# First tile of a split-precision matmul: two half passes kept for four of sixteen k-tiles, and the pair matrix filled on VectorE

### What is the reference?

```python
gram = jnp.einsum('bnd,bmd->bnm', x, x)          # x: 2048 x 32 x 64
pairs = gram[:, _IU, _JU]                        # the 496 pairs i < j
flat = x.reshape(x.shape[0], -1)                 # 2048 x 2048
h = _batchnorm(jax.nn.relu(flat @ W1 + b1), g1, beta1)   # 1024 wide
h = _batchnorm(jax.nn.relu(h @ W2 + b2), g2, beta2)      # 512 wide
hof = h @ W3 + b3                                        # 64 wide
inter = jnp.concatenate([hof, pairs], axis=1)
return inter @ Wc + bc                                   # 2048 x 1
```

### What does the change do?

The first tile takes its first four k-tiles in two half passes of 256 columns and the other twelve in one pass of 512 columns. x of the first tile is loaded in five pieces instead of six (two halves of the first four k-tiles, then four k-tiles at a time) and in another order among the W1 tiles; x of the second tile is loaded in two pieces by features. The pair matrix is filled on VectorE, two rows to an instruction, instead of row by row on GpSimd. The first two W1 tiles of the second tile's set are converted during the first tile. The diff, cut to its core:

```diff
+V_B = TILES
+HALF_K = HL_SLOTS
+COLS = (slice(0, HB), slice(HB, NT))
+PARTS = tuple((k, k + 4) for k in range(0, KT, 4))
+X_SP = {0: 0, 3: 1, 4: 2, 7: 3, 9: 4}
+W_WITH = {4: (7,), 5: (8,), 6: (9,), 7: (10, 11), 8: (12, 13), 9: (14, 15)}
+TURN_WITH = {4: (6, 7), 5: (8,), 6: (9, 10), 7: (11,), 8: (12, 13), 9: (14, 15)}
+FILL_WITH = {10: range(0, 16, 2), 11: range(16, NF - 1, 2)}
+C_AT = KT - 4
+PAR_AT = KT - 3
+X1_LEFT_AT, X1_RIGHT_AT = 8, 12
...
-        def load_part(eng, half, part, quarters):
-
-            lo, hi = PARTS[part]
+        def load_part(eng, piece, quarters):
+
+            lo, hi = PARTS[max(piece - 1, 0)]
+            groups = HALVES[piece] if piece < 2 else slice(0, BLKS)
             wide = 32 * (hi - lo)
             for q in quarters:
-                eng.dma_start(x_raw[32 * q:32 * q + 32, HALVES[half], 32 * lo:32 * hi],
-                              x_v[0, :, HALVES[half], P * lo + q * wide:P * lo + (q + 1) * wide]
-                              ).then_inc(x_part[half][part], 16)
-
-        def load_x(eng, n, quarters, done, groups=slice(0, BLKS), cols=slice(0, NT)):
-
+                eng.dma_start(x_raw[32 * q:32 * q + 32, groups, 32 * lo:32 * hi],
+                              x_v[0, :, groups, P * lo + q * wide:P * lo + (q + 1) * wide]).then_inc(x_part[piece], 16)
...
-            load_w1(0, 0)
-            load_part(sp, 0, 0, (0, 1))
-            for k in range(1, X_PART1_AT):
+            for k in range(KT):
                 load_w1(0, k)
-            load_part(sp, 0, 1, (0, 1))
-            for k in range(X_PART1_AT, X_PART2_AT):
-                load_w1(0, k)
-            load_part(sp, 0, 2, (0, 1))
-            for k in range(X_PART2_AT, KT):
-                load_w1(0, k)
+                if k in X_SP:
+                    load_part(sp, X_SP[k], (0, 1))
                 if k == WC_AT:
                     sp.dma_start(wc_pairs, Wc[HO:HO + NC, :].rearrange("a o -> o a").to_broadcast([P, NC])
                                  ).then_inc(c_loaded, 16)
-            for part in range(len(PARTS)):
-                load_part(sp, 1, part, (0, 1))
...
-            reload_x(sp, 1, 1, (0, 1), x_first, HALVES[0])
+            sp.wait_ge(w_hi, TILES)
             load_w1(1, 0)
             load_w1(1, 1)
-            sp.wait_ge(turned, KT + KT // 2)
-            load_x(sp, 1, (0, 1), x_left, HALVES[1], LEFT)
-            sp.wait_ge(turned, 2 * KT)
-            load_x(sp, 1, (0, 1), x_loaded, HALVES[1], RIGHT)
+            sp.wait_ge(turned, KT // 2)
+            load_x(sp, 1, (0, 1), x_left, LEFT)
+            sp.wait_ge(turned, KT)
+            load_x(sp, 1, (0, 1), x_loaded, RIGHT)
...
-            def fill_c():
-
-                pool.wait_ge(pool_set, 7)
-                pool.wait_ge(c_loaded, 16)
-                at = 0
-                for i in range(NF - 1):
-                    n = NF - 1 - i
-                    pool.tensor_scalar(c_rows_of[:, i, i + 1:NF], wc_pairs[:, at:at + n], row_is[:, i:i + 1], None,
-                                       ALU.mult).then_inc(c_rows, 1)
-                    at += n
+            pool.memset(c_raw[:, :], 0.0).then_inc(pool_set, 1)
...
-            for k in range(KT):
-                hi_of_w1(0, k)
-                if k in (0, 2):
-                    load_part(act, 0, 1 + k // 2, (2, 3))
-                if X_HALF1_AT <= k < X_HALF1_AT + len(PARTS):
-                    load_part(act, 1, k - X_HALF1_AT, (2, 3))
-                hi_of_x(0, k, True, slice(0, HB), first=True)
-            reload_x(act, 1, 1, (2, 3), x_first, HALVES[0])
-            for k in range(KT):
-                hi_of_x(1, k, True, slice(HB, NT))
-                if k == LEFT_AT:
-                    act.wait_ge(turned, KT + KT // 2)
-                    load_x(act, 1, (2, 3), x_left, HALVES[1], LEFT)
-                if k == KT // 2:
-                    act.wait_ge(turned, 2 * KT)
-                    load_x(act, 1, (2, 3), x_loaded, HALVES[1], RIGHT)
-                if k == KT - 2:
-                    act.wait_ge(c_built, 2)
-                    act.copy(c_hl[:, 0, :], c_full[:, :, :].rearrange("p j e -> p (j e)")).then_inc(c_split, 1)
-            for k in range(W_AHEAD):
+            hi_of_w1(0, 0)
+            load_part(act, 1, (2, 3))
+            for k in range(HALF_K):
+                hi_of_half(0, k, turned_a, x_hi_a)
+                if k + 1 < HALF_K:
+                    hi_of_w1(0, k + 1)
+                if k == 1:
+                    load_part(act, 2, (2, 3))
+            for k in range(HALF_K):
+                hi_of_half(1, k, turned, x_hi)
+                if k:
+                    hi_of_w1(0, HALF_K - 1 + k)
+                if k in (1, 3):
+                    load_part(act, 3 + k // 2, (2, 3))
+            for k in range(HALF_K, KT):
+                hi_of_x(0, k, True)
+                for w in W_WITH.get(k, ()):
+                    hi_of_w1(0, w)
+                if k == X1_LEFT_AT:
+                    act.wait_ge(turned, KT // 2)
+                    load_x(act, 1, (2, 3), x_left, LEFT)
+                if k == X1_RIGHT_AT:
+                    act.wait_ge(turned, KT)
+                    load_x(act, 1, (2, 3), x_loaded, RIGHT)
+                if KT - 3 <= k < KT - 1:
+                    hi_of_w1(1, k - KT + 3)
+            act.wait_ge(c_built, 2)
+            act.copy(c_hl[:, 0, :], c_full[:, :, :].rearrange("p j e -> p (j e)")).then_inc(c_split, 1)
+            for k in range(2, W_AHEAD):
...
+            def half_tile(cols, hi_ready, lo_ready, done, first, weights=None):
+
+                for k in range(HALF_K):
+                    pe.wait_ge(hi_ready, k + 1)
+                    pe.wait_ge(lo_ready, k + 1)
+                    if weights is not None:
+                        pe.wait_ge(w_hi, weights * KT + k + 1)
+                        pe.wait_ge(w_lo, weights * KT + k + 1)
+                    for m in range(MT):
+                        wc = slice(m * P, (m + 1) * P)
+                        mm = three(ps[m][:, cols], w_hl[:, k, 0, wc], w_hl[:, k, 1, wc],
+                                   x_hl[:, k, 0, cols], x_hl[:, k, 1, cols], first and k == 0, False)
+                    mm.then_inc(done, 1)
+
+            def tile1(v, pairs=None, weights=None, k_from=0, turn_constants=False):
...
-            tile1(0, cols=slice(0, HB), weights=0, reuse_banks=False)
-
-            tile1(1, cols=slice(HB, NT), reuse_banks=False, turn_constants=True)
-            tile1(2, pairs=0, weights=1)
+            half_tile(COLS[0], x_hi_a, x_lo_a, pe_steps_a, True, weights=0)
+            half_tile(COLS[1], x_hi, x_lo, pe_steps, False)
+            tile1(0, weights=0, k_from=HALF_K, turn_constants=True)
+            tile1(1, pairs=0, weights=1)
...
+            def fill_c(rows):
+
+                if rows.start == 0:
+                    dve.wait_ge(pool_set, 8)
+                    dve.wait_ge(c_loaded, 16)
+                table = c_rows_of.rearrange("p i j -> p (i j)")
+                for i in rows:
+                    n = NF - 1 - i
+                    at = i * (2 * NF - i - 1) // 2
+                    two = min(2, n)
+                    where = table[:, (NF + 1) * i:(NF + 1) * (i + two)].rearrange("p (r c) -> p r c", r=two)[:, :, 1:1 + n]
+                    mask = row_is[:, i:i + two].rearrange("p (r o) -> p r o", o=1).to_broadcast([P, two, n])
+                    dve.tensor_tensor(where, wc_pairs[:, at:at + two * n].rearrange("p (r c) -> p r c", r=two), mask,
+                                      ALU.mult).then_inc(c_rows, 1)
+
             def build_c():
 
                 dve.wait_ge(pool_set, 4)
                 link(dve.tensor_reduce(c_mask[:, :], ident.rearrange("p (i e) -> p e i", e=DK), AX.X, ALU.max))
-                dve.wait_ge(c_rows, NF - 1)
-                link(dve.tensor_reduce(c_raw[:, :], c_rows_of.rearrange("p i j -> p j i"), AX.X, ALU.add))
+                dve.wait_ge(c_rows, NF // 2)
+                link(dve.tensor_reduce(c_raw[:, 1:NF], c_rows_of.rearrange("p i j -> p j i")[:, 1:NF, :], AX.X, ALU.add))
...
+            def turn_first(k, half=None):
+
+                part = PART_OF[k]
+                lo, hi = PARTS[part]
+                if k == lo:
+                    dve.wait_ge(x_part[part + 1 if half is None else half], 64)
+                g = slice(0, BLKS) if half is None else HALVES[half]
+                cols = slice(0, NT) if half is None else COLS[half]
+                dve.transpose(turned_slot(True, k)[:, cols],
+                              x_raw[:, g, 32 * lo:32 * hi].rearrange("p b (a t e) -> p b a t e", t=hi - lo, e=DK)[:, :, :, k - lo, :]
+                              ).then_inc(turned_a if half == 0 else turned, 1)
+
+            def lo_of_half(half, k, ready, done):
+                dve.wait_ge(ready, k + 1)
+                dve.tensor_tensor(x_hl[:, k, 1, COLS[half]], turned_slot(True, k)[:, COLS[half]],
```

(177 more changed lines are left out.)

20 lines of the change are left out of this document (8 added, 12 removed).

### Where does the old version spend its time?

One profiled execution on the slowest core, in us unless ns is written; L12 is line 12 of the kernel. 1 busy time (PEld: TensorE's weight loads), 2 busy tenths in 40 slices (PEclk: granted clock), 3 DMA queues, 4 the chain that ended last, 5 costly groups with the idle time before them and its releaser, 6 DMA issues.

```text
span 491.6 us, 7292 instructions
## 1 busy us (share of the span) xinstructions
PE 484.1 (98%) x2328; PEld 404.7 (82%) x2328; DVE 347.1 (71%) x590; ACT 167.8 (34%) x291; POOL 168.0 (34%) x154
## 2 busy tenths in 40 slices
PE   9999999999999999999999999999999999999996
PEld 9899888888888888888888888888888888888883
DVE  3996797799858986699889825842785474542576
ACT  4642733232222312353324223322433373342321
POOL 5895699954433444577970000000000000000000
PEclk9999999999999999999999999999999999999998
DMA  8999628700690049623930292078013000000000
GB/s 227 318 253 291 206 83 197 164 0 1 130 213 1 0 87 262 185 75 84 264 73 1 49 241 54 0 152 189 0 42 129 16 1 1 0 0 0 1 1 2
DMA packets 31628, 49.06 MB, mean 100 GB/s; under 512 B 2760, under 2 KB 11116, under 8 KB 31600
## 3 DMA queue, kind: packets, MB, share of 16 engines
q1 hardware_dynamic: 20368, 31.94, 26.0%
q10 hardware_dynamic: 11232, 16.78, 14.7%
HBM read 48.70 MB, written 0.01 MB: 99 GB/s over the span
## 4 chain that ended last, share of the span: by engine, by line
PE 92%; DMA 2%; SPq 2%; DVE 2%; ACT 1%; issue 1%; ACTq 0%; DVEq 0%
PE ps L526 29%; PE ps L527 28%; PE ps L528 28%; PE ps L552 3%; PE ps L553 3%; DMA h<-in_L_rec_W_dram 2%; SPq L261 1%; SPq L238 1%; DVE sum_in L891 1%; ACT w_hl L391 1%; ACT x_hl L397 0%; DVE st L853 0%; DVE x_hl L692 0%; PE ps L625 0%; PE ps L604 0%
## 5 line engine op out<-in xcount | busy, mean ns | idle before, releaser
L526 PE MATMUL ps<-x_hl,w_hl 128*128 128x512 f32 (+1 forms) x576 | 212.3, 369 | 1.9 <-DVE x_hl L692 0.9
L527 PE MATMUL ps<-x_hl,w_hl 128*128 128x512 f32 (+1 forms) x576 | 211.7, 368 | 0.0
L528 PE MATMUL ps<-x_hl,w_hl 128*128 128x512 f32 (+1 forms) x576 | 210.8, 366 | 0.0
L526 PEld LDWEIGHTS ps<-x_hl,w_hl 128*128 128x128 f32 x576 | 108.4, 188 | 21.9 <-issue 1.5
L528 PEld LDWEIGHTS ps<-x_hl,w_hl 128*128 128x128 f32 x576 | 108.6, 189 | 18.6
L527 PEld LDWEIGHTS ps<-x_hl,w_hl 128*128 128x128 f32 x576 | 108.5, 188 | 17.5
L397 ACT CAST x_hl<-xT 128x512 fp32r<-128x512 f32 (+1 forms) x96 | 55.9, 585 | 152.7 <-PE ps L528 79.1
L692 DVE TENSOR_TENSOR x_hl<-xT,x_hl 128x512 fp32r<-128x512 f32 (+1 forms) x96 | 69.7, 728 | 48.4 <-ACT x_hl L397 46.3
L353 POOL TENSOR_TENSOR w_hl<-h,w_hl 128x512 fp32r<-128x512 f32 x48 | 69.5, 1460 | 17.9 <-ACT w_hl L391 16.7
L692 DVE TENSOR_TENSOR x_hl<-h,x_hl 128x512 fp32r<-128x512 f32 (+1 forms) x48 | 41.1, 858 | 31.4 <-ACT x_hl L397 30.0
L359 POOL TENSOR_TENSOR xT<-xT,x_hl 128x512 f32<-128x512 f32 x32 | 43.5, 1358 | 38.1 <-DVE x_hl L692 36.8
(11 more groups left out here) (95 smaller groups left out, 352.0 us busy)
## 6 DMA issues: line engine op xcount, KB each, us to landing
h<-in_L_rec_W_dram SPq DMA_DIRECT2D x48, 256.0 KB, 6.5
x_raw<-in_r_x_dram SPq DMA_DIRECT2D x12, 1024.0 KB, 10.1
x_raw<-in_r_x_dram ACTq DMA_DIRECT2D x12, 1024.0 KB, 16.0
x_raw<-in_r_x_dram SPq DMA_DIRECT2D x8, 256.0 KB, 9.1
x_raw<-in_r_x_dram ACTq DMA_DIRECT2D x8, 256.0 KB, 10.2
x_raw<-in_L_rec_W_dram SPq DMA_DIRECT2D x1, 2048.0 KB, 9.3
x_raw<-in_r_x_dram ACTq DMA_DIRECT2D x8, 128.0 KB, 7.0
x_raw<-in_r_x_dram SPq DMA_DIRECT2D x8, 128.0 KB, 9.2
```

Of the source, the lines that this page charges most:

```text
L526: pe.matmul(acc, w_hi_ap, x_hi_ap, start=start, stop=False)
L527: pe.matmul(acc, w_hi_ap, x_lo_ap, start=False, stop=False)
L528: return pe.matmul(acc, w_lo_ap, x_hi_ap, start=False, stop=stop)
```

### What were the times without the change?

| | before |
|---|---|
| median of 3 runs, us | 492.75 (491.33 to 494.35) |
| profiled execution, us | 493.36 |
| its span in the profile, us | 491.6 |
| granted TensorE clock, mean | 0.996 |
| TensorE busy | 484.1 us, 98% |
| VectorE busy | 347.1 us, 71% |
| ScalarE busy | 167.8 us, 34% |
| GpSimd busy | 168.0 us, 34% |

### What did the forecast say?

The prediction took TensorE, busy nearly the whole span at full clock, as the bound. Its terms, 1.6 + 0.8 + 0.3 - 0.5 = 2.2 us less, gave 490.5 us, range 488.3 to 493.2.

### What happened to the run time?

Slower: a run takes 1.2% more time than it did.

| | before | after |
|---|---|---|
| median, us | 492.56 (7 runs, 491.33 to 494.35) | 499.39 (7 runs, 495.50 to 502.78) |
| ratio of the runs, 95% interval | | 1.0119 (1.0085 to 1.0153) |
| profiled execution, us | 493.36 | 497.04 |
| its span, us | 491.6 | 495.3 |
| first product of the first tile, us | 8.66 | 8.45 |

The kernel is 1.2% slower where 0.4% less was forecast. The second tile starts 4.0 us later, and the span is 3.7 us longer: all of the profiled difference lies ahead of 62 us. Of the 4.0 us, 2.1 lie in the first tile itself (51.0 us from its first product to its end at 59.5, before 48.9), 2.0 in the wait at the seam to the second tile (2.67 us, before 0.63), and the first product comes 0.2 us sooner. The other 3 us of the median (6.8 us) are not in the profiled execution.

A forecast was written before the change was run, and what follows sets the result against it.

The forecast's parts named there:

- Streaming, 1.6 us: First tile, twelve k-tiles moved to 512 columns: 144 pairs of 256-column products each replaced by one product, 11 ns less each, 1.6 us less.
- Later operand waits, 0.8 us: First tile from the fifth k-tile on: steps last 2.7 us, so 0.8 us of TensorE's waits for operands go.
- 0.3 us won at the seam: Seam to the second tile: two weight conversions done earlier give back 0.3 us of the 0.6 us wait for the first ReLU.
- 0.5 us more at the early wait: First tile's fourth low part, behind a turn waiting for x: that x is sent behind one more weight tile, 0.5 us more.
- transfers that keep pace from the fifth k-tile on: First tile from the fifth k-tile: a step lasts 2.7 us, so transfers, GpSimd and VectorE keep pace.
- The fill "costs nothing on the path": Pair matrix fill moved to VectorE: some 4 us of VectorE, busy only 6.06 us of ten there, nothing on the path.
- The rival: VectorE's in-order list holds TensorE up at eight half steps and the seam, 5 us, 495.5 us; slower by over 1%: 0.06.

### Why was the prediction wrong?

The prediction took 1.6 us less for streaming, 0.8 us less for later operand waits, 0.3 us less at the seam and 0.5 us more at an early wait: 490.5 us, range 488.3 to 493.2. Measured: 499.39 us. The main cause of the loss is the seam between the first and the second tile. The change turns one k-tile of the second tile ahead instead of three, while ScalarE's list still has the high parts of three k-tiles ahead of the first ReLU. So ReLU came 5.3 us behind the first turn of the second tile (before 4.2), and TensorE waited 2.67 us for it (before 0.63). With three turns ahead put back alone the kernel took 495.24 us, 1.0040 of before (1.0017 to 1.0063), against 1.0119 (1.0085 to 1.0153) for the change: two thirds of the loss. In the profiled executions, which are not at the medians, the seam is less: it holds 2.0 of the 4.0 us by which the second tile starts later, and the three turns bring that start 1.9 us forward.

**Streaming, 1.6 us: right in size, but not kept.** The twelve k-tiles run at 222 to 227 ns per product of 512 columns, as forecast from the later tiles. In the profile the first tile nevertheless takes 51.0 us (8.45 to 59.5) where it took 48.9.

**Later operand waits, 0.8 us: the waits went.** From the fifth k-tile on TensorE's products wait for no operand in the profile of the change; what was lost in the first tile was lost ahead of it and, at the low clock, right at its start.

**0.3 us won at the seam: the step that failed most.** It counted the two weight conversions that were moved ahead and overlooked that the same diff drops two of three early turns. The wait there went from 0.6 to 2.7 us. Of these 2.0 us, 1.1 are the longer way from the first turn to ReLU; the other 0.9 come from the first turn itself, which began 2.85 us later (56.02 against 53.17) behind an end of the first tile that came 1.9 us later. The last piece of the second tile's x landed at 55.9 us; the prediction had no term for it. With the three turns back the way from turn to ReLU was 3.5 us, shorter than the 4.2 before, so the conversions may well have been worth something.

A second part of the price is the clock: in a run that sent the first tile's late piece of x wholly by SyncE's queue, a seam wait of 3.96 us was followed by twelve products 428 ns apart, at a granted clock of 0.52, in place of 228: 2.4 us more. The executions of the change agree with this: the profiled one (497.04 us) has a mean granted clock of 0.996, those at the median (499.4 us) 0.988. With the three turns back none of eight executions was below 0.991; with the last low part of the half steps put ahead of the turn that waits for x instead, two of ten were still at 0.986 (499.7 and 500.3 us). That those with the lower clock lost it at the seam is inferred from this; they have no profile, and the run with the seam wait of 3.96 us lost some clock behind a wait of 1.80 us inside the first tile too. The Trainium skill, "TensorE: Matmul & The Clock Gate", section "HAM oscillation — how this bites in real kernels", says that a wait for data can put TensorE back to its low clock, so that the work behind it starts slow; the trace agrees, with 0.50 behind the early wait of 4.40 us in the first tile.

**0.5 us more at the early wait, and transfers that keep pace from the fifth k-tile on: wrong in place and size.** The wait that was meant, for the fourth low part, is gone: TensorE runs from 8.45 to 18.48 us without a gap. In its place it waited 4.40 us ahead of the last half step. The rate of the transfers was counted, not the order of landing. The 1 MB of x that the fifth k-tile needs is half on ScalarE's queue, landed at 22.0 us, and VectorE's list has the last low part of the half steps behind the turn of that k-tile. Behind the wait TensorE lost about 1.6 us more at the low clock (twelve products of 256 columns in 2.59 us instead of 1.43, three of 512 in 1.14 instead of 0.68). The Trainium skill, "DMA: Bandwidth & Descriptors", section "Issuing engines are not separate DMA queues", says that transfers of both issuing engines end up on the same 16 DMA engines and interleave. The trace fits that: beside SyncE's longer list ScalarE's half took 11.2 to 13.5 us, SyncE's 7.7 to 8.6, and with that half moved to SyncE's queue later weight tiles came later.

**But the largest wait was not the largest loss.** With only VectorE's order mended (the last low part of the half steps put ahead of the turn that waits for x) the fifth k-tile started 2.3 us sooner and the second tile 0.94 us sooner; the kernel took 497.66 us (ratio 1.0060 to 1.0127), which cannot be told from the change. With that piece of x wholly on SyncE's queue the wait fell from 4.40 to 1.64 us and the kernel took 500.88 us: other operands came later instead. With VectorE's order mended and the three turns put back together it took 494.48 us (1.0005 to 1.0043), and the second tile started no sooner than with the three turns alone. Time won early in the first tile is mostly lost again before the second.

**The fill "costs nothing on the path": right for the change as made, wrong as a rule.** The 4 us that the prediction gave it came from no row; after the change its 16 products took 4.0 us of VectorE and no wait of TensorE lies there. With VectorE's order mended they took 7.3 to 7.4 us, and TensorE waited 1.2 us behind them (1.5 us with the three turns as well). Leaving the fill out on top of these two edits gave a profiled execution with the second tile at 57.92 us but a median of 495.48 us, so in time nothing was won.

**The rival** named (VectorE's list holds TensorE up at the eight half steps and at the seam, 5 us in all, 495.5 us) had the right engine: the list cost at the seam, through the turns that it no longer does early, and at one half step of the eight, through a turn put ahead of it. It had no chance of its own: its 495.5 us lie within 1% of before, beyond the range's upper end, and the 0.06 stood for a time over 1% slower, which is what came.

What stays open is the last 0.2 to 0.4%. The last x of the second tile landed between 53.6 and 58.0 us in the kernels profiled after the change, and loading the first tile's last half in longer rows moved that by 0.6 us only. Landing alone does not set the seam: with VectorE's order mended and the three turns put back VectorE waited 2.38 us for the pair matrix's transpose and went straight on to the first turn at 54.86 us (x had landed just ahead, at 54.7), and ScalarE waited 1.00 us, ahead of ReLU, for a weight tile that is sent only behind the pair matrix. Where the pair matrix stands in these lists was not tried.

### What carries over to other kernels?

When a stage is rewritten, list what it did for the next one (here three early turns) and check it against the order in which the next stage's engines want it; an in-order list such as ScalarE's turns one missing piece into a wait for everything behind it. Count transfers by when each piece lands, queue by queue, and not by the sum of their bytes. Before mending the largest wait, ask whether a later one bounds the same chain: here mending the order at the wait of 4.4 us brought the second tile 0.94 us forward and left the time within the noise, while three early turns at the wait of 2.7 us brought it 1.9 us forward and the median down by 4.

### What did the runs show that was not expected?

- A wait of TensorE can cost more than its length: behind idle stretches of 4.40 and 3.96 us the granted clock was 0.50 to 0.52, and the products started at 213 instead of 120 ns (256 columns) and at 428 instead of 228 ns (512 columns).
- The length of a wait alone does not tell whether the clock falls: with the idle time split in 0.79 and 2.50 us the granted clock stayed at 1.00 through 18 to 30 us, and behind the 2.67 us at the seam of the change it was 1.00, but in the run with the late piece on SyncE's queue it fell to 0.50 behind a wait of 1.80 us. What made the difference these runs do not show.
- The same 16 small products on VectorE took 4.0 us in one order of work and 7.4 us in another, where GpSimd was at work beside them for longer (4.27 us of 40 to 45 us instead of 1.55). The last eight of them took 0.76 us while GpSimd stood still, and 3.04 us while it was busy for most of that time.
